# The pieces of W1 and W3 issued by GpSimd on its own DMA queue instead of by SyncE

### What is the reference?

```python
def reference(x, Wq, Wk, Wv, Wo, W1, W2, W3):        # x: (8, 2048, 2048) f32
    xn = _layernorm(x, axis=-1)
    # attention: one score matrix for all heads
    qf, kf = xn @ Wq.T, xn @ Wk.T
    attn = softmax(einsum('hr,bir,bjr->bhij', ones, qf, kf))
    a = (attn @ (xn @ Wv.T)) @ Wo.T
    # feed-forward: gate, Walsh-Hadamard transform of the hidden vector, down product
    hidden = silu(xn @ W1.T) * (xn @ W3.T)
    f = fwht(hidden) @ W2.T                          # fwht: butterfly over 8192
    return x + a + f
```

### What does the change do?

The function that loads a piece, with its waits, moves from SyncE's program to GpSimd's. GpSimd issues the first three pieces ahead of its first casts, and each later one at the head of the phase after the one in which the piece three before it was made into operands. The waits, the ring and the order of pieces are as before; SyncE keeps the loads of w2f and t1b and the fold's stores.

```diff
 @block.sync
-            def load_piece(q):
-                if q == 0:
-                    eng.wait_ge(s1_full, full(("wvo", 1, DT - 1)))
-                if q >= 3:
-                    sums, casts, _ = piece_made(q - 3)
-                    eng.wait_ge(wsum, sums)
-                    eng.wait_ge(wcast, casts)
-                eng.dma_start(out=cols(wst, q % 3, 2048), in_=w13[q]).then_inc(wst_in[q % 3], 16)
...
-            for q in range(3):
-                load_piece(q)
-            nq = 3
-            for n in range(-1, NPH - 3):
-                while nq < 2 * HT and piece_made(nq - 3)[2] < n:
-                    load_piece(nq)
-                    nq += 1
+            for n in range(NPH - 3):
...
 @block.gpsimd
+            def load_piece(q):
+                if q == 0:
+                    eng.wait_ge(s1_full, full(("wvo", 1, DT - 1)))
+                if q >= 3:
+                    sums, casts, _ = piece_made(q - 3)
+                    eng.wait_ge(wsum, sums)
+                    eng.wait_ge(wcast, casts)
+                eng.dma_start(out=cols(wst, q % 3, 2048), in_=w13[q]).then_inc(wst_in[q % 3], 16)
...
+            for q in range(3):
+                load_piece(q)
+            nq = 3
             for it in w_items(-1, POOL_PARTS):
                 cast_piece(it)
             for n in range(NPH):
+                while nq < 2 * HT and piece_made(nq - 3)[2] < n:
+                    load_piece(nq)
+                    nq += 1
                 if n == F1_AT - 1:
                     cast_w2(0)
```

More of the change, by code:

```diff
@@ L440, in _ @@
                         store_fold(u)
-            assert nq == 2 * HT
             eng.wait_ge(wsum, len(wsum_no))
```

### What does the profiler show before the change?

The page is one execution under the profiler, slowest core; times in us unless marked ns, Lnnn a source line. Parts: engine busy times, 40 slices in busy tenths (PEclk is TensorE's granted clock), DMA queues, the critical chain, the costliest instruction groups (busy, mean ns, idle before and its releaser), DMA issues.

```text
span 3425.6 us, 47295 instructions; the slowest of 8 cores (3411.8 to 3425.6 us)
## 1 busy us (share of the span) xinstructions
PE 3274.0 (96%) x14928; PEld 1474.9 (43%) x15232; DVE 1496.6 (44%) x2048; ACT 793.2 (23%) x1271; POOL 652.0 (19%) x721
## 2 busy tenths in 40 slices
PE   7999999999999999989999999999999999999999
PEld 3544344444444444434444444444444444444444
DVE  3405725777777766756767676770000000000000
ACT  1522213333333333333434434320000000000000
POOL 3121312444444434311212121210000000000000
PEclk9999999999999999999999999999999999999999
DMA  9653424676767676646565655449778669558553
GB/s 305 218 166 129 163 77 142 190 224 195 224 197 216 200 208 196 197 154 202 184 189 184 190 184 188 155 114 314 218 238 241 191 205 279 181 177 283 181 172 111
DMA packets 288994, 666.49 MB, mean 195 GB/s; under 512 B 61808, under 2 KB 168304, under 8 KB 242160
## 3 DMA queue, kind: packets, MB, share of 16 engines
q1 hardware_dynamic: 241408, 578.91, 54.5%
q10 hardware_dynamic: 44896, 75.61, 6.6%
q0 software_dynamic: 2448, 8.91, 0.7%
HBM read 521.24 MB, written 134.22 MB: 191 GB/s over the span
## 4 chain that ended last, share of the span: by engine, by line
PE 83%; DMA 9%; issue 3%; DVE 3%; POOL 2%; SPq 1%; ACT 0%; DVEq 0%; POOLq 0%; ACTq 0%
PE ps L1013 35%; PE ps L1038 31%; PE ps L922 6%; PE ps L903 5%; DMA s_w2x<-foldev 4%; PE ps L988 3%; DMA w2f<-w 3%; DVE wc L616 1%; DMA arena<-s_w2x 1%; DMA wof<-wo 1%; POOL w2b L531 1%; DVE rt L642 1%; POOL wc L524 1%; PE ps L964 0%; PE ps L951 0%
## 5 line engine op out<-in xcount | busy, mean ns | idle before, releaser
L1038 PE MATMUL ps<-arena 128*128 128x512 bf16 x5017 | 1100.0, 379 | 7.5 <-DMA arena<-s_w2x 2.1
L1013 PE MATMUL ps<-xnT,wc 128*128 128x512 bf16 x4005 | 947.2, 380 | 4.8
L1038 PEld LDWEIGHTS ps<-arena 128*128 128x128 bf16 x5120 | 499.9, 98 | 607.4 <-issue 2.5
L1013 PE MATMUL ps<-xs,wc 128*128 128x512 bf16 x3029 | 729.2, 384 | 11.9 <-POOL w2b L531 6.9
L642 DVE TENSOR_TENSOR rt<-rt,ps 128x512 f32<-128x512 f32 x768 | 515.1, 685 | 501.9 <-PE ps L1013 474.5
L1013 PEld LDWEIGHTS ps<-xnT,wc 128*128 128x128 bf16 x4096 | 397.8, 98 | 480.0 <-issue 5.9
L717 DVE TENSOR_TENSOR outb<-ps,xr 128x1024 f32<-128x1024 f32 x30 | 35.3, 1219 | 1002.7 <-PE ps L1038 1002.7
L1013 PEld LDWEIGHTS ps<-xs,wc 128*128 128x128 bf16 x3072 | 302.1, 99 | 364.1 <-issue 18.3
L616 DVE TENSOR_TENSOR wc<-wst 128x512 bf16<-128x512 f32 x512 | 396.5, 795 | 0.0
L794 ACT ACTIVATE foldev<-ps 128x512 bf16<-128x512 f32 x512 | 304.1, 594 | 311.0 <-PE ps L988 182.5
L522 POOL CAST wc<-wst 128x512 bf16<-128x512 f32 x256 | 196.2, 787 | 823.5 <-PE ps L1013 801.8
(11 more groups left out here) (42 smaller groups left out, 702.3 us busy)
## 6 DMA issues: line engine op xcount, KB each, us to landing
arena<-s_w2x SPq DMA_DIRECT2D x160, 1024.0 KB, 5.7
wst<-w SPq DMA_DIRECT2D x128, 1024.0 KB, 6.7
w2f<-w SPq DMA_DIRECT2D x256, 256.0 KB, 5.9
s_hid<-hout ACTq DMA_DIRECT2D x128, 256.0 KB, 2.8
s_t<-foldev SPq DMA_DIRECT2D x256, 128.0 KB, 6.1
t1b<-s_t SPq DMA_DIRECT2D x256, 128.0 KB, 4.6
s_w2x<-foldev SPq DMA_DIRECT2D x256, 128.0 KB, 4.8
arena<-s_hid SPq DMA_DIRECT2D x32, 1024.0 KB, 11.2
```

Source lines behind the costliest of these rows:

```text
L1013: mm = eng.matmul(bank(PROD.index(m)), wc_part(mat, m, k // 4)[:, (k % 4) * 128:(k % 4 + 1) * 128], cols(xop, k, 512), start=(k == 0), sto ...
L1038: return eng.matmul(bank(blk % 2 * 4 + tt), res_slot(tb, g)[:, k * 512 + tt * 128:k * 512 + (tt + 1) * 128], cols(w2x_slot(n), k, 512), st ...
```

### What were the times without the change?

| | before |
|---|---|
| median of 3 runs | 3443.74 us |
| lowest, highest run | 3435.52, 3713.84 us |
| profiled execution, its time | 3427.33 us |
| its span (slowest core) | 3425.6 us |
| TensorE busy (matmul) | 3274.0 us, 96% |
| VectorE, ScalarE, GpSimd busy | 1496.6, 793.2, 652.0 us |
| issue to landing, a piece of 1 MB | 6.7 us (median) |
| granted TensorE clock, mean of the core | 0.992 |

### What happened to the run time?

Run time went down by 1.2%.

Four runs of the changed kernel had a median of 3394.76 us (3393.9 at the lowest), four of the kernel before 3440.98 us, 46 us apart. One run of each kernel (3922.86 and 3713.84 us) fell in a slow state, seen in the changed kernel's run as a lower granted clock on its cores, and is left out of the ratio of 0.9875, 95% interval 0.9854 to 0.9896, a gain of 1.25%. The profiled execution took 3393.9 us, against 3427.33 before; core 2, which the rows of before come from, went from a span of 3425.6 to 3390.8 us.

What follows compares the result with a forecast made beforehand. TensorE was taken to set the second stage's time, losing it in waits of the fold's matmuls. Gains of 35.6 + 5 + 5 less 10, about 35 us off 3443.74, gave 3408 us, range 3372 to 3455.

Steps and rivals of the forecast that it cites:

- The 35.6 us that TensorE waited for evictions: Second fold: TensorE's waits for ScalarE's evictions, read as stores blocked behind SyncE's wait for pieces; all 35.6 us gained.
- Some 5 us of clock: Second stage: granted clock of 0.99 over 680 us, put down to such stalls; some 5 us gained, an estimate.
- The casts of W2, 43.8 us, mostly stay: First fold: TensorE's 43.8 us of waits for GpSimd's casts mostly remain, about 33 us of them behind GpSimd's double sums.
- up to 10 us are lost to GpSimd's new wait: First fold: GpSimd waits where SyncE did, delaying a cast by up to 0.6 us, 16 times; 10 us lost at most.
- 5 us come back from loads that no longer queue: First fold: loads of W2 no longer queue behind pieces, giving back about 5 us.
- The strongest other way: First fold: issuing 1 MB costs GpSimd say 3 us, stalls 96 us against 40 gained: 3500 us; over 2% slower 0.07.

### Why was the prediction right or wrong?

The forecast was 3408 us, about 35 us off, and 3394.76 us came, 46 us off the median (33 us between the two profiled executions). Direction and size were right; one step that carried the sum was only half right, and one gain was missed. That the two errors nearly cancelled was luck.

The main cause of the outcome is twofold. In the second fold, where the 838.4 us fell to 811.5, about half comes from stores of evicted folds. Before, such a store went out late, after SyncE's wait for the pieces, and right behind two pieces of 1 MB in the same queue. It took both to lose the time. With GpSimd made to wait for VectorE's sums at the head of each phase, as in the changed kernel, but the pieces left as they were, the stretch took 824.9 us; moving the pieces behind the second fold of a phase in SyncE's own program, on its own queue, took it to 811.6. Order alone was enough. Leaving SyncE to wait where it did, and moving only the pieces to GpSimd's queue, took 812.6 us. The queue alone was enough too, and the change altered both.

The other half is a side effect: in the changed kernel GpSimd stands in the wait for VectorE's sums and so keeps its casts and sums off VectorE's products. Giving it that wait in the kernel before, and nothing else, took the stretch from 838.4 to 824.9 us; letting it run ahead again in every fourth phase of the changed kernel took it from 811.5 back to 829.0.

- *"The 35.6 us that TensorE waited for evictions is SyncE's blocking, and goes."* This is the step that failed. The wait fell to 13.7 us. What stays is ScalarE's own order: an eviction stands behind ScalarE's work on VectorE's results, 0.59 and 0.34 us in turn. Ten of the 33 waits of the kernel before were already of that 0.59 us. What went is only in part blocked stores: in the second fold, with the blocking removed but GpSimd free to run ahead, the waits were still 29.9 us; with SyncE blocked as before and the pieces on GpSimd's queue they were 13.5.
- *Some 5 us of clock.* The second fold on core 2 shrank by 27.4 us, of which 21.9 are foldev waits; 5.5 are left. The granted clock of the stretch went from 0.99 to 1.00, and TensorE's busy time there fell by 5.1 us for the same 3592 matmul records. The term held, though 1% of the 680 us that it was estimated from would be 6.8.
- *The casts of W2, 43.8 us, mostly stay; up to 10 us are lost to GpSimd's new wait, and 5 us come back from loads that no longer queue.* The new waits came as sized, 16 times some 0.67 us or 10.9 us, though one phase later than I put them. With GpSimd's cast put ahead of the piece they went. About as much came back, since the irregular waits of the kernel before went, so the total is unchanged: GpSimd's own waits for loads of W2, which before stood in SyncE's program behind the pieces, fell from 340.4 to 7.5 us in the first fold (TensorE's total was 50.7 and 50.2 us with the three that the trace shows before a matmul of a product instead of a fold's).
- *Not in the sum:* the first loads of t1b, the second fold's input, stood in SyncE's program behind the wait for two pieces, one wait of 10.9 us. It went with the change and came back (11.3 us) when SyncE was made to wait as before with the pieces on GpSimd's queue, so here it is order and not the queue. It accounts, within the few us of spread, for the gain of the first fold, 7.6 us, and is the main reason why the errors cancelled: 21.9 and 5.5 and 10.9 us, with the casts at nothing, make 38, near the 34.8 us that core 2's span lost.
- *The strongest other way, a piece costing GpSimd 3 us to issue:* it took 559 ns.

How contention can work here is told by a page of the Trainium skill, "SBUF — State Buffer", section "Who interferes with whom": a VectorE instruction with both inputs in SBUF contends with a GpSimd instruction that reads SBUF, and one with at most one SBUF input, outside the two-port modes, does not. The traces agree: VectorE's products into hout, both inputs in SBUF, have means from 719 to 857 ns in the second fold, while its instructions into rt with one input in PSUM (rt<-rt,ps) stay at 684 or 685 ns in every one of these kernels. On core 2 of the kernel before, 26 of 122 hout products overlapped a sum of GpSimd, 12 of them no cast, and those 12 took 1.73 us on average against 0.69 where GpSimd was idle; in the changed kernel none overlapped a sum.

Still open: why the medians show more (46 us) than the two profiled executions (33), and why the granted clock of the first fold rises from 0.99 to 1.00 when GpSimd's cast goes ahead of the piece, which is worth 16 us there beside 10.3 us of waits.

### What carries over to other kernels?

A DMA moved to another engine takes its waits along: count what the old engine's program now reaches earlier, and what the new engine's compute now reaches later. A later start can be a gain as well, where the held-back work would have run beside another engine's and slowed it. Before a wait is put down to its nearest releaser, look whether the same wait stands in a kernel without that releaser; here TensorE's waits for evictions had two causes of about equal size, and removing either one gave about half of the second fold's gain (11.0 or 13.5 of 26.9 us). A queue of its own was not needed: in one profiled execution with the pieces left on SyncE's queue, issued later in its program, and GpSimd made to wait as here, the second fold took 811.6 us, as in the changed kernel, and the first 917.1 instead of 940.8.

### What did the runs show of the hardware that was not expected?

Two VectorE products of 128 x 512 with both inputs in SBUF took 2.65 us beside a sum of GpSimd and the end of its casts, and 1.29 us without; the sum took 1.70 us against a median of 1.27. In the second fold of all eight kernels (core 2) a single such product took 0.68 to 0.69 us where GpSimd was idle, 0.88 to 0.94 us on average where it overlapped casts alone, and, in the five kernels where this came about, 1.57 to 1.75 us where it overlapped a sum alone. A DMA of 1 MB costs GpSimd 570 ns to issue and SyncE 328 (medians of core 2). A store of 128 KB that followed two pieces of 1 MB on one queue landed 8.4 us after its issue. With the pieces on GpSimd's queue, and SyncE blocked all the same, the store at that place landed after 2.0 us, but the next one took 9.0, and ScalarE's waits for stores were no shorter in sum (54.9 us against 31.7): a queue of its own did not make every small store fast.
